# Keys and values begun behind the third chunk, in a ring of three buffers, with two batches kept on chip

### What does this kernel compute?

```python
# 1. recurrent mixer, 16 heads of 8: r, k, v, g projected from x and x shifted by a step
r = sigmoid(x_r @ W_r.T + b_r); k = l2norm(x_k @ W_k.T + b_k); v = l2norm(x_v @ W_v.T + b_v)
g = silu(x_g @ W_g.T + b_g)
def step(state, (r_t, k_t, v_t)):                 # 100 steps, one after the other
    err = state @ k_t - v_t
    state = dec * state - et * outer(err, k_t)
    state = state * where(n > max_norm, max_norm / n, 1.0)     # n = norm of state
    return state, state @ r_t
wkv_n = (wkv - mean) / sqrt(var + 1e-5) * gn_weight + gn_bias  # mean, var over all steps of a head
x = layernorm(x + (wkv_n @ W_o.T + b_o) * g)
# 2. cross attention, 16 heads of 8, keys and values from ctx (32, 1444, 128)
k = ctx @ Wk + bk; v = ctx @ Wv + bv
x = layernorm(x + softmax(q k^T / sqrt(8)) v @ Wo + bo)
# 3. mixture of 8 experts (three layers each), the best 2 weighted by the gate
x = layernorm(x + sum_e cw[e] * expert_e(x))
```

### What does the change do?

- Only the first 9 units are projected ahead. The other 12 stand between the half batches of keys and values, in PSUM bank 7; the 7 gate units stand between the last batches. A list, `plan()`, gives the order to TensorE and ScalarE.
- VectorE turns the late units between steps of the recurrence, by `TURN_AT`.
- Context, keys and values have three buffers each; the third key and value buffer lies in the memory of x1.
- Batches 0 and 1 come last and are copied straight into the tiles that the attention reads; their stores to DRAM follow behind and their loads are dropped.
- The negated v is made on GpSimd.

```diff
+EARLY = FIRST[2]
+NB3 = 3
+KEEP = 2
+ORDER = (*range(KEEP, B), *range(KEEP))
+
+
+def plan():
+
+    late, gate = list(range(EARLY, NUN)), list(range(NUN, NUN + NCK))
+    out = []
+    for p in range(B):
+        if p == B - KEEP:
+            out += [("unit", i) for i in gate]
+            gate = []
+        for half in range(2):
+            out += [("kv", p, 3 * half + i) for i in range(3)]
+            if late:
+                out.append(("unit", late.pop(0)))
+            elif gate and p >= B - KEEP - 4:
+                out.append(("unit", gate.pop(0)))
+        if p == 4:
+            out.append(("square", 2))
+        if p == 6:
+            out.append(("root", 2))
+    return out
+
+
+TURN_AT = {}
+for _k in range(NUN - EARLY):
+    TURN_AT.setdefault(max(2, int(2.42 * _k + 1.5)), []).append(EARLY + _k)
+SUMS2_AT, NORM2_AT, KK2_AT = 23, 30, 32
...
+            for p in range(NB3):
+                load_ctx(p)
+            for p in range(B):
+                u = p % NB3
+                if p + NB3 < B:
+                    sp.wait_ge(kv_posted, KV * (p + 1))
+                    load_ctx(p + NB3)
+                if p < B - KEEP:
+                    sp.wait_ge(kv_copied, KV * p + 3)
+                    sp.dma_start(v_d[ORDER[p]], vbuf[u].rearrange("p k h n -> p (k h n)")).then_inc(v_out[u], 16)
+                    sp.wait_ge(kv_copied, KV * (p + 1))
+                    sp.dma_start(k_d[ORDER[p]], kbuf[u][:, :]).then_inc(k_out[u], 16)
...
-            for u in range(2):
-                sp.wait_ge(v_out[u], 8 * B + 16)
-                sp.wait_ge(k_out[u], 8 * B + 16)
-                load_k(u, u)
-                load_v(u, u)
+            for u in range(NB3):
+                sp.wait_ge(v_out[u], 16 * len(range(u, B - KEEP, NB3)))
+                sp.wait_ge(k_out[u], 16 * len(range(u, B - KEEP, NB3)))
+            sp.wait_ge(kv_copied, KV * B)
+            for b in range(KEEP):
+                sp.dma_start(v_d[b], vst[b].rearrange("p k n -> p (k n)")).then_inc(kept_out, 16)
+                sp.dma_start(k_d[b], kT[b][:, :]).then_inc(kept_out, 16)
+            sp.wait_ge(kept_out, 32 * KEEP)
...
+            def project_kv(p, part):
+
+                u, i = p % NB3, part % 3
+                if part == 0:
+                    pe.wait_ge(ctx_in[u], 16 * (p // NB3 + 1))
+                if p == 0:
+                    pe.wait_ge(evacuated, part + 1 + (NBK if part < EARLY - NBK else 0))
+                else:
+                    pe.wait_ge(kv_copied, KV * (p - 1) + part + 1)
+                if part < 3:
                     for t in range(4 * i, 4 * i + 4):
                         m = rows_of(t)
                         last = nc.tensor.matmul(ps[0:m, i, t % 4 * C:(t % 4 + 1) * C],
                                                 ctx_s[u][:, t * 128:t * 128 + m], wv_s[:], start=True, stop=True)
                     last.then_inc(kv_posted, 1)
...
+                if i >= EARLY:
+                    pe.wait_ge(evacuated, i)
+                elif i >= NBK:
                     pe.wait_ge(evacuated, i - NBK + 1)
-                o = ps[:, i % NBK, 0:32 * n]
+                o = ps[:, i % NBK if i < EARLY else 7, 0:32 * n]
...
             pe.wait_ge(mixed_w, 2)
-            for i, (w, c) in enumerate(UNITS):
+            for i in range(EARLY):
+                w, c = UNITS[i]
                 if w == 1:
                     pe.wait_ge(xT_in[XPART_OF[c]], 16)
                 project(i, w, c)
             pe.wait_ge(consts_in, 16 * 12)
             pe.wait_ge(early_in, 16 * 4)
+            for part in range(2, 4):
+                pe.wait_ge(xT_in[part], 16)
+            for what, *of in plan():
+                if what == "kv":
+                    project_kv(*of)
+                elif what == "unit":
+                    project(of[0], *(*UNITS, *GUNITS)[of[0]])
+            pe.wait_ge(evacuated, NUN + NCK)
             nc.tensor.matmul(ps[:, 7, 0:1], wo_s[:], vecc[:, 7:8], start=True, stop=True).then_inc(gnb_posted, 1)
             pe.wait_ge(bv_spread, 1)
             nc.tensor.matmul(ps[0:T, 7, 128:128 + C], bvb, wxo_s[:], start=True, stop=True).then_inc(gnb_posted, 1)
-
-            pe.wait_ge(evacuated, NUN)
-            with pe.Fori(0, B // 2) as i:
-                project_kv(2 * i, 0)
-                project_kv(2 * i + 1, 1)
-            pe.wait_ge(kv_copied, KV * (B + 1))
-            for i, (w, c) in enumerate(GUNITS):
-                project(NUN + i, w, c)
-            pe.wait_ge(evacuated, NUN + NCK)
+            pe.wait_ge(kv_copied, KV * B)
...
+            def copy_kv(p, part):
+
+                kept = p >= B - KEEP
+                u = ORDER[p] + NB3 if kept else p % NB3
+                act.wait_ge(kv_posted, KV * p + part + 1)
+                if not kept and p >= NB3:
+                    if part == 0:
+                        act.wait_ge(v_out[u], 16 * (p // NB3))
+                    if part == 3:
+                        act.wait_ge(k_out[u], 16 * (p // NB3))
...
+            def follow(events, after):
+                for what, *of in events:
+                    if what == "kv":
+                        p, part = of
+                        if p == B - KEEP and part == 0:
+                            act.wait_ge(turned, NUN)
+                            for x in vst4:
+                                nc.scalar.activation(x[:, 0:KT - 1, :, D], vbuf[0][:, 0:KT - 1, :, D], ACT.Copy)
+                                nc.scalar.activation(x[:, KT - 1, :, :], vbuf[0][:, KT - 1, :, :], ACT.Copy).then_inc(kept_set, 1)
+                            act.wait_ge(kept_set, KEEP)
+                        copy_kv(p, part)
+                    elif what == "unit":
+                        evacuate(of[0], *(*UNITS, *GUNITS)[of[0]], after)
+                    elif what == "square":
+                        square(of[0], after)
+                    else:
+                        root(of[0])
...
             with act.Else():
-                def minus_v(m):
-                    act.wait_ge(normed, 1 + sum(4 * m + 4 >= hi for _, hi in ROWS[:-1]))
-                    if m >= 2:
-                        act.wait_ge(recur, STEPS * (4 * m - 4))
-                    dst = prods[:, 4 * (m % 2):4 * (m % 2) + 4, :, D]
-                    nc.scalar.activation(dst, rkv[:, 4 * m + 1:4 * m + 5, 64:96], ACT.Copy, scale=-1.0
-                                         ).then_inc(act_recur, 1)
-
                 span(0)
                 span(1)
-                minus_v(0)
-                minus_v(1)
-                span(2)
-                minus_v(2)
-                parts = [(b, part) for b in range(B) for part in range(KV)]
-                ahead = T // 4 - 3
-                for m in range(ahead):
-                    minus_v(m + 3)
-                    for b, part in parts[len(parts) * m // ahead:len(parts) * (m + 1) // ahead]:
-                        copy_kv(b, b % 2, part)
-                for i, (w, c) in enumerate(GUNITS):
-                    evacuate(NUN + i, w, c)
+                follow(events, True)
...
+                def minus_v(m):
+                    pool.wait_ge(normed, 1 + sum(4 * m + 4 >= hi for _, hi in ROWS[:-1]))
+                    if m >= 2:
+                        pool.wait_ge(recur, STEPS * (4 * m - 4))
+                    nc.gpsimd.tensor_scalar(prods[:, 4 * (m % 2):4 * (m % 2) + 4, :, D],
+                                            rkv[:, 4 * m + 1:4 * m + 5, 64:96], -1.0, None, ALU.mult
+                                            ).then_inc(minus_v_set, 1)
...
+                    if t % 4 == 0 and 8 <= t + 4 < T:
+                        minus_v(t // 4 + 1)
...
-                step(0)
-                step(1)
-                norm(link, 1)
-                kk_of(1)
-                turns(9, 11)
-                for t in range(2, 7):
+                for t in range(T):
                     step(t)
-                    turns(2 * t + 7, 2 * t + 9)
-                sum_squares(2)
-                step(7)
-                step(8)
-                norm(link, 2)
-                kk_of(2)
-                for t in range(9, T):
-                    step(t)
+                    if t == 1:
+                        norm(link, 1)
+                        kk_of(1)
+                    for i in TURN_AT.get(t, ()):
+                        turn(i, *UNITS[i])
+                    if t == SUMS2_AT:
+                        sum_squares(2)
+                    if t == NORM2_AT:
+                        norm(link, 2)
+                    if t == KK2_AT:
+                        kk_of(2)
...
+                if g == 0:
+                    dve.wait_ge(v_out[NB3 - 1], 16 * len(range(NB3 - 1, B - KEEP, NB3)))
+                    dve.wait_ge(k_out[NB3 - 1], 16 * len(range(NB3 - 1, B - KEEP, NB3)))
```

More of the change, by code:

```diff
@@ L43 @@
 VW = D + 1
-ARENA = 42732
+ARENA = 42880
 UC = 8 * T
@@ L138, in build @@
         eps_s = sb("eps_s", [128, 1])
-        x1 = sb("x1", [T, B, C])
+        x1_all = sb("x1_all", [128, B * C])
```

(107 more changed lines are left out.)

### What did one profiled run look like?

The page is one execution under the profiler, slowest core; times in us unless marked ns, Lnnn a source line. Parts: engine busy times, 40 slices in busy tenths (PEclk is TensorE's granted clock), DMA queues, the critical chain, the costliest instruction groups (busy, mean ns, idle before and its releaser), DMA issues.

```text
span 1221.3 us, 31188 instructions
## 1 busy us (share of the span) xinstructions
PE 1122.6 (92%) x11511; PEld 576.8 (47%) x11511; DVE 593.2 (49%) x1861; ACT 875.2 (72%) x1354; POOL 85.1 (7%) x131
## 2 busy tenths in 40 slices
PE   8548888886879999999999999999999997899997
PEld 3335555553743444444444444444444443677775
DVE  6999887876741313122131313122131311688886
ACT  4435555553258989898999989898989987465654
POOL 1114333330000000000000000000000000000000
PEclk9779999998989999999999999999999999899999
DMA  4039999997021213122221213121221210000000
GB/s 127 1 136 332 362 351 374 368 363 300 1 53 59 105 53 106 53 90 70 77 82 59 100 53 106 53 94 65 77 82 63 97 53 2 2 8 14 7 14 14
DMA packets 33031, 135.21 MB, mean 111 GB/s; under 512 B 4464, under 2 KB 11612, under 8 KB 32988
## 3 DMA queue, kind: packets, MB, share of 16 engines
q1 hardware_dynamic: 32988, 134.71, 31.4%
HBM read 81.09 MB, written 53.61 MB: 110 GB/s over the span
## 4 chain that ended last, share of the span: by engine, by line
PE 82%; DVE 8%; DMA 6%; ACT 2%; issue 1%; SPq 0%; DVEq 0%; ACTq 0%
PE ps L557 29%; PE ps L571 25%; DMA arena<-ctxT_dram 6%; PE ps L473 5%; PE ps L708 5%; PE ps L479 4%; PE ps L696 4%; PE ps L701 4%; PE ps L553 1%; DVE arena L1007 1%; PE ps L526 1%; PE ps L689 1%; PE ps L539 1%; DVE arena L1035 1%; PE ps L525 1%
## 5 line engine op out<-in xcount | busy, mean ns | idle before, releaser
L876 ACT ACTIVATE arena<-ps 128x400 f32<-128x400 f32 (+4 forms) x864 | 610.1, 761 | 70.0 <-PE ps L557 41.1
L557 PE MATMUL ps<-arena 32*128 32x400 f32 (+1 forms) x3072 | 383.1, 545 | 4.9 <-DVE arena L1282 4.9
L571 PE MATMUL ps<-arena 128*18 128x200 f32 x6144 | 335.8, 336 | 0.2 <-ACT arena L876 0.2
L571 PEld LDWEIGHTS ps<-arena 128*18 128x18 f32 x6144 | 142.1, 97 | 261.6 <-issue 114.5
L1286 DVE COPY arena<-ps 128x400 f32<-128x400 f32 x32 | 18.4, 574 | 381.2 <-PE ps L571 381.2
L557 PEld LDWEIGHTS ps<-arena 32*128 32x128 f32 (+1 forms) x3072 | 127.1, 177 | 135.0 <-ACT arena L876 102.5
L473 PE MATMUL ps<-wv_s,arena 128*128 128x128 f32 (+1 forms) x768 | 102.2, 288 | 42.2 <-DMA arena<-ctxT_dram 14.9
L473 PEld LDWEIGHTS ps<-wv_s,arena 128*128 128x128 f32 (+1 forms) x768 | 89.9, 192 | 69.7 <-ACT arena L796 43.5
L789 ACT ACTIVATE arena<-ps 128x512 f32<-128x512 f32 (+1 forms) x96 | 48.5, 565 | 76.0 <-DMA v_d<-arena 68.8
L479 PE MATMUL ps<-arena,wk_s 128*128 128x482 f32 (+1 forms) x192 | 87.9, 594 | 0.0
L963 POOL TENSOR_TENSOR arena<-arena 128x256 f32<-128x256 f32 x100 | 72.8, 728 | 174.9 <-DVE arena L1147 174.1
(11 more groups left out here) (156 smaller groups left out, 879.0 us busy)
## 6 DMA issues: line engine op xcount, KB each, us to landing
v_d<-arena SPq DMA_DIRECT2D x32, 864.0 KB, 8.8
arena<-v_d SPq DMA_DIRECT2D x32, 864.0 KB, 4.5
arena<-ctxT_dram SPq DMA_DIRECT2D x34, 722.0 KB, 6.9
k_d<-arena SPq DMA_DIRECT2D x32, 722.0 KB, 9.5
arena<-k_d SPq DMA_DIRECT2D x32, 722.0 KB, 4.1
out_dram<-arena SPq DMA_DIRECT2D x8, 200.0 KB
arena<-w_dram SPq DMA_DIRECT2D x3, 512.0 KB
arena<-xT_dram SPq DMA_DIRECT2D x2, 512.0 KB, 4.5
```

What stands on the lines that cost most here:

```text
L557: return nc.tensor.matmul(ps[0:m, bank, 0:4 * T], kT[u][lo:lo + 32, t * 128:t * 128 + m], qbd[u][lo:lo + 32, :, :], start=True, stop=True)
L571: last = nc.tensor.matmul(ps[32 * j:32 * j + 2 * VW, ACC, un * 200:un * 200 + 200], vst[u][0:m, t, c:c + 2 * VW], pexp[t % 3][0:m, o:o + 200],
L876: nc.scalar.activation(pexp[t % 3][0:m, 4 * T * lo:4 * T * hi].rearrange("p (a n) -> p a n", a=hi - lo), ps[0:m, bank:bank + hi - lo, 0:4 ...
```

### What were the times without the change?

| what | value |
|---|---|
| median of 3 runs | 1223.46 us |
| the profiled execution's own time | 1223.19 us |
| its span | 1221.3 us |
| PE, DVE, ACT, POOL busy | 1122.6, 593.2, 875.2, 85.1 us |
| copies of values L789, 96 of them | 48.5 us busy, 76.0 us idle before them |
| copies of keys L796, 96 of them | 61.3 us busy, 8.3 us idle before them |
| 150 to 200 us: DMA share, rate, PE clock | 1.00, 365 GB/s, 1.00 |
| 50 to 100 us: DMA share, rate, PE clock | 0.33, 118 GB/s, 0.73 |
| 300 to 325 us: DMA share, PE clock | 0.12, 0.82 |
| root of the second group's norms, L758 on ACT | from 28.19 us, 1.92 us |
| loads of keys, values, context | 32 of 722.0 KB, 32 of 864.0 KB, 34 of 722.0 KB |

### What happened to the run time?

The kernel now needs 3.0% less time.

The kernel after takes 1186.47 us (median of 4 runs, 1185.99 to 1187.84) where the kernel before takes 1223.53 us beside it: ratio 0.9699, 95% interval 0.9682 to 0.9716, or 37.1 us less. The profiled execution has a span of 1184.6 us.

A forecast was written before the change was run, and what follows sets the result against it. Recurrence on VectorE and DMA-bound keys and values end close together, either may be last; VectorE resumes near 260 us, 36 us earlier. 1223.5 - 36 + 3 = 1190.5 us; predicted 1190.0 us, range 1183 to 1202.

The forecast's parts named there:

- 28.9 us leave the recurrence: Between 88 and 282 us: VectorE's 28.9 us wait for the negated v goes, so its statistics end at 258.7 us.
- the gates no longer stand before the root: After VectorE's statistics: its 7.95 us wait for ScalarE's root behind the gates goes, if keys and values have ended.
- The 7.95 us of wait: In the kernel before, from 287.6 us: VectorE waits for a root that stands behind the gates on ScalarE.
- The root was forecast at 1.28 us: ScalarE's root after the statistics: it takes 1.28 us as before, so VectorE resumes near 260 us.
- 3 us for the second chain and for GpSimd: At the statistics: 3 us added for keys and values ending close to the recurrence and for GpSimd's added work.
- the limit of 253 us: Keys and values: each microsecond they end past 253 us delays VectorE, whose statistics wait for a small matmul behind them.
- keys and values by 250 us: The keys and values chain ends at about 250 us: 36 + 193.5 = 229.5 us, plus 10 us and some 10 us.
- the 193.5 us of the stage before: Keys and values of 32 batches in the kernel before, from 88.13 to 281.64 us, taken over as their length.
- bound by DMA at 365 GB/s: Keys and values: 70 MB take 192 us at 365 GB/s, so the chain can't be much faster.
- 36 us for the start: First copy of keys and values, behind the first nine units and ScalarE's root that ended at 30.1 us: estimated 36 us.
- 20 us for the late units: 12 projection units among keys and values: 10 us of TensorE, some 10 us of their buffer waiting for VectorE's turns.

### Why was the prediction right?

**The main cause.** I forecast 1190 us, and the kernel took 1186.5 us. It got 37.1 us faster because VectorE, after the recurrence and its statistics, goes on at 258.54 us instead of 295.58 us, 37.04 us earlier; the 926 us behind it are as they were. In eight kernels the time follows this one point to within 3 us. VectorE could come there earlier only because both chains that meet there were shortened: the recurrence no longer waits 28.9 us for a negated v from ScalarE, and keys and values, with their gate units, end at 247.9 us, before the root of the variance is wanted at 258.2 us, instead of the gates ending behind 293 us. Moving the negation to GpSimd alone brought the recurrence to its new end (257.56 us), but VectorE then waited 21.16 us for the root, and the time was 1207.5 us.

**Right: 28.9 us leave the recurrence.** I set VectorE's statistics to end at 258.7 us; they ended at 258.17 us. The negation takes 0.65 us on GpSimd, and a step of VectorE still takes 1.85 us.

**Right: the gates no longer stand before the root.** The 7.95 us of wait became 0.36 us. The root was forecast at 1.28 us; that was the table load, which ScalarE now does at 247.87 us, while it waits, and the root takes 0.30 us. That term was 1 us too large.

**Wrong term: 3 us for the second chain and for GpSimd.** I took the two chains to end close together. Copies ended at 247.86 us, TensorE's small matmul was not waited for, and 9.05 us were spare on ScalarE. On the way by the small matmul, which ended at 247.57 us and was wanted at 252.58 us, 5.0 us were spare: the limit of 253 us that I had set for the second chain was right. The term is 0. It and the root are the gap between 1190.5 and 1186.5 us.

**Right end, wrong reason: keys and values by 250 us.** I took the 193.5 us of the stage before over whole, as bound by DMA at 365 GB/s, and added 36 us for the start and 20 us for the late units. Three things in it were wrong, and that the end came out within 2 us of the measured 247.9 us is luck.

- The stage did not begin at 88.13 us. In the kernel before, ScalarE's copies had begun at 65.86 us and then stood 16.33 us behind a negation, so the 193.5 us hold 30 batches and not 32. With the negation alone moved they no longer stood, and that gave most of that run's 15.3 us.
- The rate was not bound by DMA at 365 GB/s. With three buffers the eighth to the thirtieth batch take 134.0 us, with two 149.7 us: the share of 1.00 at 365 GB/s was the traffic of a ring of two, in which ScalarE waited for stores and TensorE for contexts, and not the ceiling. With three buffers TensorE was busy for 49.99 of the 50 us from 100 us on, at 408 GB/s, and a batch took 5.4 us: DMA was not what held it there.
- The seven gate units between the last batches had no term. The forecast gave each batch 6.05 us (193.5 over 32). From the eighth to the 27th they took 5.70 us, and the last six took 42.1 us instead of 34.2 us, as the gate units stand between them. By the forecast's terms the eighth batch comes at 98.3 us; it came at 97.39. From there the 25 batches were 8.6 us cheaper than forecast and the gate units 7.9 us dearer, and the two cancelled.

**Which part of the change counted.** With the negation put back on ScalarE the kernel took 1209.3 us (part of that is where I placed it), with two buffers 1196.1 us. Without the two kept batches it took 1186.8 us: nothing. Without the early start it took 1189.1 us with three buffers, where VectorE went on only 0.23 us later, but 1205.9 us with two buffers, 9.8 us more than with the early start (at a lower TensorE clock in part of the stage, so it can be less). Read the other way, the third buffers are worth 9.7 us with the early start and 16.8 us without it: each does in part what the other does. In these runs the early start pays only where keys and values are the last to end. With it the copies begin at 33.52 us instead of 65.17 us, but most of that is spent by the eighth batch: the 12 units between, and one wait of 8.5 us for the turns, bring that batch to 97.39 us, and without the early start it comes at 99.55 us. Whether the early start is worth 0 or 3 us with three buffers is open.

### What carries over to other kernels?

When two chains meet, what one part of a change is worth depends on which chain ends last without it: tell the spare time of the other at the meeting point before adding parts, on every way by which it arrives. Here ScalarE stood 9 us before the root, but the small matmul that TensorE does behind the keys was only 5.0 us early, and 5.0 us is what the runs followed: with two buffers the keys ended 15.5 us later and VectorE went on 10.5 us later. A small operation on a third engine that serves both chains in program order can hold up both; look for its waits in both directions. Third buffers that remove the waits for stores and loads can be worth more than an earlier start (here 9.7 us against 0 to 3 us).

### What did the runs show of the hardware?

A DMA share of 1.00 was not a ceiling. From 100 to 150 us, first the run with the negation alone moved (two buffers), then the one without early start (three buffers), as stretch and its length, busy us of PE, weight loads, DVE, ACT and POOL with instructions, granted clock, DMA share, GB/s:

```profile
100.00:150.00 50.00, 43.52 (x234) 28.76 (x233) 50.00 (x164) 26.62 (x53) 26.16 (x40) 1.00 0.99 364
```
```profile
100.00:150.00 50.00, 49.80 (x267) 33.20 (x266) 50.00 (x163) 31.83 (x63) 26.51 (x42) 1.00 1.01 413
```

The share stays at one while the rate rises from 364 to 413 GB/s, and a store of values takes longer to land (8.9 us before, 13.1 us after, medians of 100 to 220 us): more transfers are under way at a time. The Trainium skill, "Perfetto Trace Analysis", section "Identifying the Most-Contended Engine", calls occupancy misleading for the 16 DMA engines and looks at HBM utilization instead; these two rows agree that the share alone misleads (0.99 at 364 GB/s, 1.01 at 413 GB/s).

The same negation takes 0.43 us on ScalarE and 0.65 us on GpSimd (128x128, f32), and yet the slower engine was the better place, as it waits for nothing but the recurrence.
